# Moving the base of the last residual from GpSimd to VectorE in a two-layer graph kernel

### Which function is being tuned?

```python
# layer 0
agg = (adj @ x) / max(sum(adj), 1e-6)
x1 = layernorm(x + relu(concat([x, agg]) @ W.T))
# layer 1: hypergraph convolution, twice; H = (adj != 0), w = first row of adj
#   conv(x, W, b) = Dn * (H @ (Be * (H.T @ (x @ W.T)))) + b      (W1: 512 -> 1024, W2: 1024 -> 512)
h = layernorm(relu(conv(x1, W1, b1))) * gamma + beta
y = conv(h, W2, b2) + x1
out = layernorm(x1 + y)
```

### Which lines change?

The base of a graph is made by two `scalar_tensor_tensor` operations of DVE in place of four GpSimd operations, from the same sources into the same buffer: first `v_all * dn + b2`, then `x1 * 2 + base`. The scratch tile `beta_y` and two semaphores go. In the DVE program the base of the first graph of a pair stands after `evict_Bb` and ahead of `incidence`, that of the second after `evict_Aa` and ahead of `invert_count`. For graph 0 alone it stands after the low parts of W2 are made. POOL's other operations stay as they are, in the same order.

```diff
--- before.py
+++ after.py
@@ -154,7 +154,6 @@
         stage_a = sb("stage_a", [P, K0, D])
         base_y = stage_a[:, 0:4, :]
         r1 = stage_a[:, 4:6, :]
-        beta_y = stage_a[:, 6, :]
         st0 = sb("st0", [P, 6])
         st1 = sb("st1", [P, 6])
         sum_h = sb("sum_h", [P, 2])
@@ -237,8 +236,7 @@
         z_done, z_hi_done, z_lo_done = sem("z_done"), sem("z_hi_done"), sem("z_lo_done")
         z_transposed = [sem("z_transposed0"), sem("z_transposed1")]
         u_ready, u_hi_done, u_lo_done = sem("u_ready"), sem("u_hi_done"), sem("u_lo_done")
-        half_done, beta_done, bias_done, base_done = (
-            sem("half_done"), sem("beta_done"), sem("bias_done"), sem("base_done"))
+        half_done, base_done = sem("half_done"), sem("base_done")
         y_ready, r1_done, st1_done, mv1_done, sd1_done, rs1_done, nb1_done, y_done = (
             sem("y_ready"), sem("r1_done"), sem("st1_done"), sem("mv1_done"), sem("sd1_done"),
             sem("rs1_done"), sem("nb1_done"), sem("y_done"))
@@ -417,44 +415,15 @@
                 pool.wait_ge(u3_scaled, i + 2)
                 nc.gpsimd.tensor_tensor(h[:, 1, 0:D], h[:, 1, 0:D], b1_all[:, 0:D], ALU.add).then_inc(u3_biased, 2)
 
-            def half_base(n, s, b, p):
-                pool.wait_ge(x1_done, n + 1)
-                pool.wait_ge(dq_done, n + 1)
-                if later(n, 4):
-                    pool.wait_ge(r1_done, n - 3)
-                if later(n, 1):
-                    pool.wait_ge(bias_done, n)
-                else:
-                    pool.wait_ge(v_copied, 1)
-                    pool.wait_ge(bias_loaded, 32)
-                    pool.wait_ge(w_lo_done, len(parts))
-                nc.gpsimd.tensor_tensor(base_y[:, b, :], x1[:, s, :], b2_all[:, :], ALU.add).then_inc(half_done, 1)
-                nc.gpsimd.tensor_scalar_mul(beta_y, v_all[:, :], dn[:, p, 2:3]).then_inc(beta_done, 1)
-
-            def bias_base(n, b):
-                pool.wait_ge(half_done, n + 1)
-                pool.wait_ge(beta_done, n + 1)
-                nc.gpsimd.tensor_tensor(base_y[:, b, :], base_y[:, b, :], beta_y, ALU.add).then_inc(bias_done, 1)
-
-            def base(n, s, b):
-                pool.wait_ge(bias_done, n + 1)
-                nc.gpsimd.tensor_tensor(base_y[:, b, :], base_y[:, b, :], x1[:, s, :], ALU.add).then_inc(base_done, 1)
-
             def iteration(i, e):
                 if within(i - 4, GRAPHS):
                     bias_u3(i - 4)
                     bias_u4B(i - 4)
                 if within(i - 2, GRAPHS):
                     sum_1(i - 2)
-                    half_base(i - 2, 0, 2 * ((e + 1) % 2), 2 * ((e + 3) % 4))
-                    bias_base(i - 2, 2 * ((e + 1) % 2))
-                    base(i - 2, 0, 2 * ((e + 1) % 2))
                     bias_e1(i - 2)
-                    half_base(i - 1, 1, 2 * ((e + 1) % 2) + 1, 2 * ((e + 3) % 4) + 1)
                     sum_u4(i - 2)
-                    bias_base(i - 1, 2 * ((e + 1) % 2) + 1)
                     bias_u4A(i - 2)
-                    base(i - 1, 1, 2 * ((e + 1) % 2) + 1)
                     gxB2_low(i - 2)
 
             for i in range(-4, 8, 2):
@@ -1368,6 +1337,21 @@
                 nc.vector.scalar_tensor_tensor(out=u_lo[:, :], in0=uy_ps[:, :], scalar=U_SCALE, in1=u_hi[:, :],
                                                op0=ALU.mult, op1=ALU.subtract).then_inc(u_lo_done, 1)
 
+            def make_base(n, s, b, p):
+                dve.wait_ge(dq_done, n + 1)
+                if later(n, 4):
+                    dve.wait_ge(r1_done, n - 3)
+                else:
+                    dve.wait_ge(v_copied, 1)
+                    dve.wait_ge(bias_loaded, 32)
+                    dve.wait_ge(w_lo_done, len(parts))
+                nc.vector.scalar_tensor_tensor(out=base_y[:, b, :], in0=v_all[:, :], scalar=dn[:, p, 2:3], in1=b2_all[:, :],
+                                               op0=ALU.mult, op1=ALU.add).then_inc(half_done, 1)
+                dve.wait_ge(half_done, n + 1)
+                dve.wait_ge(x1_done, n + 1)
+                nc.vector.scalar_tensor_tensor(out=base_y[:, b, :], in0=x1[:, s, :], scalar=2.0, in1=base_y[:, b, :],
+                                               op0=ALU.mult, op1=ALU.add).then_inc(base_done, 1)
+
             def residual1(n, s, b, p):
                 dve.wait_ge(y_ready, n + 1)
                 dve.wait_ge(base_done, n + 1)
@@ -1496,6 +1480,9 @@
                     node_scale(i - 2, 0, 2 * ((e + 3) % 4))
                 if within(i - 4, GRAPHS):
                     evict_Bb(i - 4, 2 * ((e + 2) % 4) + 1)
+                if within(i - 2, GRAPHS):
+                    if not is_first(i - 2):
+                        make_base(i - 2, 0, 2 * ((e + 1) % 2), 2 * ((e + 3) % 4))
                 if within(i + 2, GRAPHS):
                     incidence(i + 3, (e + 1) % 2, 1)
                 if within(i, GRAPHS):
@@ -1535,6 +1522,7 @@
                     sum_4(i - 2)
                 if is_first(i - 2):
                     weights_low(W2_AT, len(parts))
+                    make_base(0, 0, 0, 0)
                 if within(i, GRAPHS):
                     dve.wait_ge(st0_done, i + 1)
                     positive_degree(i)
@@ -1566,6 +1554,7 @@
                     aggregate1()
                 if within(i - 2, GRAPHS):
                     evict_Aa(i - 2, 2 * ((e + 3) % 4))
+                    make_base(i - 1, 1, 2 * ((e + 1) % 2) + 1, 2 * ((e + 3) % 4) + 1)
                 if within(i + 2, GRAPHS):
                     invert_count(i + 2)
                 if within(i, GRAPHS):
```

### What does the profiler show before the change?

One profiled execution on the slowest core, in us unless ns is written; L12 is line 12 of the kernel. 1 busy time (PEld: TensorE's weight loads), 2 busy tenths in 40 slices (PEclk: granted clock), 3 DMA queues, 4 the chain that ended last, 5 costly groups with the idle time before them and its releaser, 6 DMA issues.

```text
span 2359.5 us, 43945 instructions
## 1 busy us (share of the span) xinstructions
PE 2315.2 (98%) x11600; PEld 1361.6 (58%) x11600; DVE 1943.2 (82%) x4779; ACT 1523.5 (65%) x2733; POOL 1380.3 (58%) x985
## 2 busy tenths in 40 slices
PE   7899999999999999999999999999999999999996
PEld 5465565565565565565555555555655655655652
DVE  6888888888888888888888888888888888888884
ACT  5566666666666666666666666666666666666664
POOL 3656656656556566556556556556556556566563
PEclk8999999999999999999999999999999999999998
DMA  5232332332332233233233233223323323323312
GB/s 192 56 79 72 95 81 71 89 86 72 80 92 75 76 89 81 76 85 85 77 81 89 76 77 94 76 72 98 76 72 94 81 71 95 80 71 86 76 41 63
DMA packets 328828, 193.38 MB, mean 82 GB/s; under 512 B 276720, under 2 KB 293120, under 8 KB 328640
## 3 DMA queue, kind: packets, MB, share of 16 engines
q1 hardware_dynamic: 328384, 190.90, 31.4%
q0 software_dynamic: 256, 0.79, 0.1%
HBM read 90.97 MB, written 33.55 MB: 53 GB/s over the span
## 4 chain that ended last, share of the span: by engine, by line
PE 94%; DVE 1%; issue 1%; ACT 0%; DMA 0%; SPq 0%; DVEq 0%; ACTq 0%
PE uy_ps L680 9%; PE uy_ps L681 9%; PE uy_ps L686 9%; PE xw_ps L473 5%; PE l_ps L473 5%; PE xw_ps L479 5%; PE l_ps L474 5%; PE xw_ps L474 5%; PE l_ps L479 5%; PE hx_ps L501 3%; PE hx_ps L502 3%; PE hx_ps L505 3%; PE hz_ps L501 2%; PE hz_ps L505 2%; PE hz_ps L502 2%; PE hy_ps L505 2%
## 5 line engine op out<-in xcount | busy, mean ns | idle before, releaser
L680 PE MATMUL uy_ps<-w_hi,zT 128*128 128x512 f16 x1024 | 391.1, 382 | 6.9 <-DVE stage_a L1379 6.9
L681 PE MATMUL uy_ps<-w_lo,zT 128*128 128x512 f16 x1024 | 389.6, 380 | 0.0
L388 POOL TENSOR_TENSOR S<-gxB 128x256 f32<-128x256 f32 x64 | 70.9, 1107 | 412.9 <-issue 391.6
L686 PE MATMUL uy_ps<-w_hi,zT 128*128 128x512 f16 x1024 | 242.6, 380 | 0.0
L811 ACT ACTIVATE z_hi<-h,mvh 128x1024 f16<-128x1024 f32 x128 | 146.2, 1142 | 130.6 <-DVE mvh L1345 103.3
L473 PE MATMUL xw_ps<-w_hi,xT_hi 128*128 128x512 f32 x512 | 220.3, 430 | 0.0
L401 POOL TENSOR_TENSOR h<-h,b_all 128x512 f32<-128x512 f32 x64 | 97.3, 1520 | 210.1 <-ACT h L924 210.1
L473 PE MATMUL l_ps<-w_hi,xT_hi 128*128 128x512 f32 x512 | 214.3, 419 | 1.8 <-DVE r L1232 1.5
L432 POOL TENSOR_SCALAR stage_a<-v_all,dn 128x512 f32<-128x512 f32 x128 | 210.6, 1645 | 0.0
L474 PE MATMUL xw_ps<-w_lo,xT_hi 128*128 128x512 f32 x512 | 202.3, 395 | 0.0
L474 PE MATMUL l_ps<-w_lo,xT_hi 128*128 128x512 f32 x512 | 202.0, 395 | 0.0
(11 more groups left out here) (203 smaller groups left out, 6726.3 us busy)
## 6 DMA issues: line engine op xcount, KB each, us to landing
x_in<-in_x_pair SPq DMA_DIRECT2D x128, 512.0 KB, 3.6
out<-stage_a SPq DMA_DIRECT2D x128, 256.0 KB, 2.3
adj_in<-in_adj_pair SPq DMA_DIRECT2D x128, 128.0 KB, 2.2
stage_a<-in_W0T SPq DMA_DIRECT2D x4, 512.0 KB, 6.7
stage_a<-in_W2T SPq DMA_DIRECT2D x4, 512.0 KB, 9.3
zT<-z_hi SPq DMA_TRANSPOSE x128, 3.3
zT<-z_lo SPq DMA_TRANSPOSE x128, 3.2
h<-in_W1T SPq DMA_DIRECT2D x2, 512.0 KB, 8.9
```

The costliest lines, as they stand in the source:

```text
L680: nc.tensor.matmul(uy_ps[:, :], zT[:, s, 0, k, :], w2_hi[:, k, :], start=(k == 0), stop=False)
L681: nc.tensor.matmul(uy_ps[:, :], zT[:, s, 0, k, :], w2_lo[:, k, :], start=False, stop=False)
L686: done = nc.tensor.matmul(uy_ps[:, :], zT[:, s, 1, k, :], w2_hi[:, k, :], start=False, stop=(k == KH - 1))
```

### How fast was the old version?

| | before |
|---|---|
| median of 3 runs | 2361.57 us |
| the profiled execution, its time and span | 2361.58 us, 2359.5 us |
| PE busy | 2315.2 us (98%) |
| DVE busy | 1943.2 us (82%), 4779 instructions |
| ACT busy | 1523.5 us (65%) |
| POOL busy | 1380.3 us (58%), 985 instructions |
| mean granted TensorE clock | 0.992 |

### What did the forecast say?

The prediction took TensorE to set the pace: a steady sum of 0 and 1 to 2 us gained at the start gave 2361.6 - 1.5 = 2360.1 us. It predicted 2360.0 us, range 2354 to 2370.

### Faster or slower?

Change in run time: +0.27%.

| | before | after |
|---|---|---|
| median (lowest to highest) | 2361.84 us (2360.51 to 2363.47), 8 runs | 2367.89 us (2366.71 to 2370.52), 8 runs |
| ratio after / before, 95% interval | | 1.0027 (1.0016 to 1.0038) |
| span of the profiled execution | 2359.5 us | 2368.1 us |
| PE busy | 2315.2 us | 2320.3 us |
| DVE busy | 1943.2 us | 2000.5 us (84%) |

The changed kernel is slower by 0.27%, 6 us by the medians. The profiled execution of after is one of its slower ones (2369.88 us), so that the spans of the two traces lie 8.6 us apart.

What follows compares the result with a forecast made beforehand.

Steps and rivals of the forecast that it cites:

- TensorE sets the pace, and the removed GpSimd work is off its path: Steady part: TensorE busy 950.00 us from 300 to 1250 us; removing POOL's 5.6 us per graph gains nothing there.
- 1.36 us of DVE work per graph, 0.6 us of it given back per pair: DVE gets two operations of about 0.68 us per graph; an operation stretched beside POOL work shortens from 1.13 to 0.54 us.
- The second insertion, ahead of the input of `make_G`, as the tight place: Second graph's base on DVE: the input has 1.1 us of slack before TensorE, comes 0.85 us later and just fits.
- The strongest way to the other side: Input of `make_G` comes 0.2 us too late for TensorE in each of 60 pairs: 2372 us; slower by over 0.2%: 0.24.
- The first insertion falls into a DVE idle of 1.1 us: First graph's base in DVE's order: claimed to fit into 1.1 us in which DVE idles.
- Steady sum: 0, at most 0.1 us a pair late: Steady part, both insertions together: no change for TensorE, at most 0.1 us late per pair of graphs.
- The start: DVE's 4.31 us and TensorE's 2.62 us waits go, 1.36 us of DVE work precedes first S_lo; net 1 to 2 us gained.
- The sum: Whole kernel: 2361.6 - 1.5 = 2360.1 us; within 0.2% 0.52, faster or slower by over 0.2% 0.24 each.

### Why was the prediction wrong?

**The main cause.** The kernel became slower (2361.84 to 2367.89 us) because the first graph's base, 1.43 us of DVE work, stands ahead of the low part of z, where the pair of graphs that follows a turn of the loops has no room for it. There DVE is already 2.3 us behind its place in the other pairs, and the low part of z ends 1.9 us later than before. The DMA transposes wait for it, ScalarE's squares wait for the transposes, and the high and low parts of the sums follow. TensorE lost 9.1 us in 13 such pairs, by the two traces: about 5 us where it waits for the low part of the sums, and 4.2 us where it next waits for DVE, at the input of `make_G`, with the second graph's base in front of it and no pause of DVE since those sums. With the first base moved behind the low part of z, and nothing else changed, the kernel took 2360.39 us (2362.63 us before on that chip), and the same 13 pairs lost 0.45 us. With the first base alone on DVE they lost 8.6 us, so the second base is not needed for the loss.

**TensorE sets the pace, and the removed GpSimd work is off its path: right.** POOL's busy time fell by 711 us and no pair became shorter than 35.63 us.

**1.36 us of DVE work per graph, 0.6 us of it given back per pair: the work right, the return too small.** The two operations took 0.743 and 0.692 us, 1.43 us a graph. DVE's busy time grew by 57 us where 184 us were added, because operations that had stretched beside GpSimd's work ran at 0.53 instead of 0.89 us (`normalise_x1`), and four tiny ones at 104 instead of 182 us in sum. The net is 0.9 us a pair, where the forecast's terms leave 2.1 us. The Trainium skill, "SBUF — State Buffer", section "SBUF: two separate sides", says that DVE and GpSimd share a port pair that one of them holds for a whole instruction; the trace agrees in that these operations shortened when GpSimd's work went.

**The second insertion, ahead of the input of `make_G`, as the tight place: not where it was read, and late only behind a turn.** The slack of 1.1 us came from a pair without a turn. In such pairs of the changed kernel the input was ready 1.7 us ahead of TensorE, more than the 0.25 us that the sum left. Behind a turn it was ready 2.3 us ahead before and just in time after, and TensorE came 0.32 us late in each of the 13 pairs. That loss is not the second base's own: with the first base moved behind the low part of z it was gone. The strongest way to the other side was priced at 0.2 us in each of 60 pairs and put there; the loss was about 0.7 us in each of 13 pairs and began at the first insertion.

**"The first insertion falls into a DVE idle of 1.1 us": the step that failed.** It was read from one pair, which followed no turn. There it holds: the low part of z ended 13.86 us into the pair, against 13.63 us in most such pairs before. Behind a turn that idle time does not exist: DVE ran with no pause over 0.3 us from its first operation to the low part of z and beyond, in the kernel before too. "Steady sum: 0, at most 0.1 us a pair late" was then right for three pairs of four, and the average over a loop pass was not asked for. Two rows of DVE's waits before the change would have told (us in total, times, longest). The idle time in question, ahead of L1126, stands there 48 times and in none of the 13 pairs behind a turn; the turn stands there 13 times, ahead of `scale_adj`.

```profile
DVE incT L1126 <- PE adj_ps L521: 61.8, 48, 1.6
...
DVE adj_norm L1120 <- issue: 22.9, 13, 2.0
```

**The start: direction right, size short.** The waits for GpSimd's first base, 4.31 us on DVE and 2.62 us on TensorE, went, as said, and the first low part of the sums came later, as said. Forecast was a gain of 1 to 2 us, the traces show 3.0 us. The end of the kernel was taken as unchanged; it lost 2.3 us by the traces, in part at `u_lo`, for which TensorE waits 3.93 us instead of 2.37, with the base again in front of it in DVE's order.

**The sum.** Predicted were -1.5 us; it was +6 us by the medians: -3.0 at the start, +9.1 behind the turns and +2.3 at the end in the profiled execution, which is about 2 us slower than the median one. That the turn became longer by itself (DVE idles 2.2 us there instead of 1.76 us) is a part of it, but not enough alone: with the first base behind the low part of z the turn was as long (2.25 us) and the loss gone. It may well be a needed part. An estimate from the means: behind a turn the low part of the sums was ready 1.5 us before it would have held TensorE up; the base's 1.43 us fit into that, and with the 0.49 us by which DVE now starts later behind the turn they do not. Whether the base in its place would have cost something with a turn of 1.76 us was not tried.

### What carries over to other kernels?

In a loop that is software-pipelined over several engines, read slack from the iteration that follows the turn, not from one in the middle of the body: an engine that waits for nothing there has no room for an insertion, however much it idles on average. Work that nobody needs soon belongs behind the operation that feeds the longest chain of other engines (here the low part of z: DMA, ScalarE, DVE, TensorE); with the base moved there the same change was no slower than the original (ratio 0.9991, interval 0.9981 to 1.0000), where it had been 0.27% slower.

### What did the runs show of the hardware?

A turn of a loop is not free, and its price depends on more than the number of instructions. From DVE's branch to the first instruction at the top of the loop body passed, in the mean, 2.88 us before (582 instructions a pass), 3.34 us after (614), 3.39 us with only the first base on DVE and 4.89 us with only the second (598 in both), and 4.09 us with the doubled body (1218). DVE is idle for the part of it that finished work does not cover, 1.76 to 4.06 us. In each of these turns the instruction DMA queue moved two to four packets of 8 KB in that gap. The Trainium skill, "Runtime: NRT & Kernel Launch", section "Instruction fetch mechanics", says that a taken branch whose target is outside the two blocks held must fetch it before execution goes on; the traces agree in kind, with the times above. That the place of the loop's edges in those blocks makes the difference between 3.39 and 4.89 us would fit that section, but was not tried here.

The cost of the turn can also reach an engine through another: with no turn of its own DVE waited up to 2.1 us for ScalarE, which idled 3.0 us at its turn.
